# The first layer's mixing on TensorE: eight groups written out, or a loop over them

### What is the reference?

```python
x = x + _L0_conv_ref(_gn(x), L0_conv_w1, L0_conv_w2)
x = x + _L1_conv_ref(_gn(x), L1_conv_w_re, L1_conv_w_im, L1_conv_idx0, L1_conv_idx1)
```

```python
oc1 = jnp.einsum('bxyi,ioxy->bxyo', x_ft[:, :M1, :M2, :], w1)
oc2 = jnp.einsum('bxyi,ioxy->bxyo', x_ft[:, -M1:, :M2, :], w2)
```

### Which lines change?

TensorE's Python loop over the groups becomes a loop that the engine runs, whose counter `g` is a register: the program holds the instructions of one group in place of eight. The awaited values are then worked out from the register. A new semaphore `go` is incremented after the four waits that come before each block of matmuls; nothing waits on it.

```diff
+        go = sem("go")
...
-                for g in range(NGX):
+                with pe.Fori(0, NGX) as g:
                     for half in range(2):
                         pe.wait_ge(xn_pos[half], g + 1)
                         pe.wait_ge(xn_neg[half], g + 1)
...
                             pe.wait_ge(y_saved[hk], g + 1)
                             pe.wait_ge(wo_ready[hk], 2 * g + 2)
+
+                            pe.sem_inc(go, 1)
                             dst = bank(4 + hk).rearrange("p (r y b) -> p r y b", r=2, b=B)
```

### What does the profiler show before the change?

How to read it: one execution, slowest core, us unless ns; L and a number is a source line. 1 busy time by engine, 2 the same in 40 slices (tenths; PEclk the granted TensorE clock), 3 DMA queues, 4 the chain that set the end, 5 groups by cost and what they waited for, 6 DMA issues and landing times. The chain is left out here.

```text
span 1304.9 us, 31849 instructions
## 1 busy us (share of the span) xinstructions
PE 1213.7 (93%) x13232; PEld 752.3 (58%) x13232; DVE 789.6 (61%) x1020; ACT 505.9 (39%) x783; POOL 530.1 (41%) x492
## 2 busy tenths in 40 slices
PE   4999999999999799965799999999999999999994
PEld 2665666566566599965665555455555545555441
DVE  5887786778676676778534444545445454454543
ACT  1444444444444598850334233142332414324210
POOL 6877777777775398871211011110201112011000
PEclk9999999999999899997999999999999999999997
DMA  9989888988887266726638999999999999999997
GB/s 366 350 329 345 329 324 330 340 314 349 330 339 207 51 124 125 132 41 181 179 118 345 425 418 426 426 423 426 428 424 423 426 425 429 422 426 424 417 427 309
DMA packets 148009, 426.45 MB, mean 327 GB/s; under 512 B 98304, under 2 KB 98432, under 8 KB 131504
## 3 DMA queue, kind: packets, MB, share of 16 engines
q1 hardware_dynamic: 138272, 288.71, 59.7%
q0 software_dynamic: 9616, 135.88, 25.2%
HBM read 290.35 MB, written 134.22 MB: 325 GB/s over the span
## 5 line engine op out<-in xcount | busy, mean ns | idle before, releaser
L1237 PE MATMUL ps<-work_mem,ct 128*128 128x512 f32 x1024 | 478.8, 606 | 7.0 <-DVE right_mem L1293 4.0
L683 DVE BATCH_NORM_STATS2 right_mem<-work_mem 128x512 f32 (+1 forms) x512 | 307.0, 679 | 102.1 <-DMA work_mem<-x 101.6
L1237 PEld LDWEIGHTS ps<-work_mem,ct 128*128 128x128 f32 x1024 | 182.6, 190 | 197.6 <-issue 142.9
L1293 DVE TENSOR_TENSOR right_mem<-ps,right_mem 128x1024 f32<-128x1024 f32 x128 | 156.4, 1224 | 224.3 <-PE ps L1237 163.9
L1264 ACT COPY work_mem<-ps 128x512 f32<-128x512 f32 x256 | 137.4, 589 | 352.5 <-PE ps L1222 352.4
L515 PE MATMUL ps<-work_mem,ct 128*32 128x512 f32 x1024 | 247.8, 604 | 0.0
L1293 DVE TENSOR_TENSOR left_mem<-ps,left_mem 128x1024 f32<-128x1024 f32 x128 | 156.6, 1224 | 108.3 <-PE ps L1237 103.6
L1222 PEld LDWEIGHTS ps<-ct,work_mem 64*128 64x128 f32 x2048 | 126.2, 190 | 94.9 <-issue 94.7
L473 POOL TENSOR_TENSOR right_mem<-work_mem 128x1024 f32<-128x1024 f32 x64 | 153.1, 2392 | 63.8 <-PE ps L523 46.5
L473 POOL TENSOR_TENSOR ct<-work_mem 128x1024 f32<-128x1024 f32 x64 | 153.4, 2396 | 39.4 <-PE ps L523 39.0
L1222 PE MATMUL ps<-ct,work_mem 64*128 64x128 f32 x2048 | 150.1, 287 | 3.0 <-ACTq L942 2.7
(11 more groups left out here) (125 smaller groups left out, 1170.5 us busy)
## 6 DMA issues: line engine op xcount, KB each, us to landing
work_mem<-x SPq DMA_DIRECT2D x128, 1024.0 KB, 9.0
left_mem<-x POOLq DMA_DIRECT2D x32, 2048.0 KB, 14.5
right_mem<-x POOLq DMA_DIRECT2D x32, 2048.0 KB, 14.9
out<-left_mem SPq DMA_DIRECT2D x32, 2048.0 KB, 15.5
out<-right_mem SPq DMA_DIRECT2D x32, 2048.0 KB, 13.0
work_mem<-w SPq DMA_DIRECT2D x64, 256.0 KB, 4.9
work_mem<-v SPq DMA_DIRECT2D x40, 64.0 KB, 2.3
spec_mem<-idx POOLq DMA_DIRECT2D x2, 207.5 KB, 4.9
```

The lines of the kernel that those rows point to most:

```text
L683: last = nc.vector.bn_stats(bn[:, 4 * i + 2 * k + wh, 6 * g:6 * g + 6], xr[:, 2 * wh:2 * wh + 2, :, CG * g:CG * g + CG])
L1237: last = nc.tensor.matmul(bank(2 * (e % 2) + d), bh[:, P * t:P * t + P], uu[:, 1024 * j + 512 * d:1024 * j + 512 * d + 512], start=True, s ...
L1293: nc.vector.tensor_tensor(piece, bank(2 * (e % 2), 2), piece, ALU.add).then_inc(y_taken[e % 2], 1)
```

### How long did it take before?

| | |
|---|---|
| time, median of 3 runs | 1310.77 us (1310.47 to 1310.98) |
| the profiled execution, its own time | 1306.77 us |
| its span in the trace | 1304.9 us |
| TensorE busy | 1213.7 us (93% of the span) |
| mixing matmuls, line 804 | 4096 in the trace, 124.8 us busy, from 444.8 to 577.0 us |
| their weight loads | 4096 in the trace, 122.9 us busy |
| instructions in the trace | 31849 |

### What was predicted before the run?

The prediction took TensorE to bound the first layer's mixing. From 1310.8 us it added 16 us for branch fetches and 2 us for register work, and took off 2 us of old pauses: 1327 us, range 1304 to 1346.

### Did it help?

Run time went down by 0.9%.

The changed kernel takes 1300.57 us (median of 4, 1297.83 to 1302.27) beside 1310.88 us before (1310.47 to 1311.2): ratio 0.991, 95% interval 0.9882 to 0.9937. It is 0.9% faster, a small difference but clear of the noise; 1327 us had been forecast, and the range began at 1304.

A forecast was written before the change was run, and what follows sets the result against it.

The forecast's parts named there:

- TensorE bounds the stage, and what it loses passes to the end: First layer's mixing: other engines wait for TensorE, busy 17.72 of 18.00 us from 458 to 476 us, so it has no slack.
- The old pauses are late packets: TensorE's 13 "issue" pauses in the mixing, 7.4 us in all, were thought to be instruction packets that came late.
- The count of packets: The mixing stage's 8192 instructions were said to fill about 29 packets of 16 KB, one loop pass about 3.7.
- At a backward branch nothing can have been fetched ahead if earlier packets are gone: At each of the loop's seven backward branches TensorE waits for a whole fetch, estimated at 2.3 us; 16 us in all.
- the 2 us for work on registers: Register work in TensorE's loop, guessed at 0.3 us a pass, adds 2 us.
- The forecast's other term: A few of TensorE's old pauses in the mixing go, saving 1 to 2 us.
- The rival, 1304 us: The loop's body, about 60 KB, stays in TensorE's store; branches cost nothing, seven eighths of 7.4 us go; chance about a fifth.

### Why was the prediction wrong?

**The main cause.** The kernel became faster because the loop's body stays in TensorE's store of instructions. Before, the stage's code arrived in 32 packets of 256 instructions, some of them late beside bursts of weight loads, and TensorE, which bounds the stage, stood still 13 times for 7.4 us. After, it stood once, for 0.9 us, in the first pass; 28 packets fewer were fetched (78 for 106), and the stage, from the first to the last of its mixing matmuls, took 124.2 us for 132.4. Three runs show each part: with a body of two groups, which did not stay, the kernel was 1.2% slower than before; with the weight loads of groups 1 to 7 left out, code written out had no pause and gained 1.0%, without any loop; with both the loop and no such loads it gained 0.9%, with a stage of 123.9 us for 121.8 written out, so the pauses were all that the loop had to give.

**TensorE bounds the stage, and what it loses passes to the end: right in the main.** With the loads of groups 1 to 7 left out, the stage was 13.6 us shorter than in a written-out run on the same chip, and the kernel 13.5 us faster. How much is given back behind the stage is told below.

**The old pauses are late packets: right.** They lie 256 instructions, or a multiple, apart, not at the semaphore waits, and each of the 13 ends 1.3 to 1.6 us after a packet has landed; adding the increments of the unread semaphore to the written-out code left the time as it was (ratio 1.0001). The count of packets was off: the forecast had about 29 for the stage and 3.7 for a pass, the trace shows 32 and a little over four. No term of the sum hung on it.

**"At a backward branch nothing can have been fetched ahead if earlier packets are gone": the step that failed.** The forecast took them to be gone, and charged each of the seven branches a whole fetch, 2.3 us, 16 us in all. The condition did not hold. A body of 1024 matmuls and weight loads, with some instructions for waits, is still there at the branch, and 3633 matmuls in a row ran over all seven branches. So the 16 us for them, and the 2 us for work on registers, were some 1.5 us together: 0.2 us a branch more than the same place of written-out code. The forecast's other term falls with the same step: it let 1 to 2 us of the old pauses go, and 12 of the 13 went. Had the body been gone, the 2.3 us would have been too few: with two groups a pass, TensorE stood for 5.9, 4.5 and 4.1 us at the three branches, and some 2 us more went after each, while the granted clock was at 0.50.

The Trainium skill ("Runtime: NRT & Kernel Launch", Instruction fetch mechanics) gives TensorE a store of 2048 instructions filled in blocks of 256. The traces agree: 28 packets for 7168 instructions, a body of 1024 and a little stays, a body of 2048 and a little does not. The same section of the Trainium skill says that a taken branch out of a window of two blocks forces a fetch. Here the traces differ, since a branch back over four packets cost no pause, and the measurement decides; the section works the two out for 32 KiB, not for the 128 KiB that it gives TensorE.

**The rival, 1304 us: the right mechanism, given a fifth, and too small.** It counted seven eighths of the idle time that the trace shows, 6.5 us. But a pause costs more than its idle time, since matmuls of some 220 ns overlap and the last ones before a pause run out alone. At 29.3 ns each, as in the written-out run without the loads, the 3897 matmuls that stood behind 452 us in the kernel before take 114 us; they took 125 us, so the pauses cost 11 us, where 7.4 us show as idle. Of that, the loop keeps one pause (1.2 us by the same measure) and adds 0.2 us of its own work a pass, some 1.5 us (forecast: 0.3 us): 11 - 1.2 - 1.5 gives 8 us, and the stage shows 8.2. The range's lower end was that rival's time itself, with no room for its size to be off.

**From 8 us in the stage to 10 us between medians: not settled in full.** How many packets come late differs from run to run: two written-out traces have 7.4 us in 13 pauses and 9.2 us in 16. And the profiled execution before took 1306.77 us, 4 us under the median of the timed ones, so that trace is likely to show too little. The two profiled executions, before and after, differ by 4.5 us only: the stage after began 1.2 us later, and of the 7.0 us by which it ended earlier, 4.0 us were left at the first matmul of the inverse stage. Of the 3.0 us given back, 2.0 us are the wait of this matmul: it waited 2.7, 2.1 and 3.0 us in the traces of written-out code, 4.7, 3.9 and 3.9 us with the one-group loop. Why was not tried.

### What carries over to other kernels?

When an engine bounds a stage with many short instructions, count the pauses that wait for nothing, and see whether they lie a fixed number of instructions apart: then they are likely to be late code, and the times at which packets of instructions land, just before the pauses end or not, can tell. Here either fewer bytes of code or fewer transfers beside it removed them. A loop removes them if its body stays in the engine's store; on TensorE one group of 1024 instructions did, and twice that turned a gain of 0.9% into a loss of 1.2%. Keep such a body well below the size at which it must be fetched anew, and look at the packets of the instruction queue to see which of the two it is.

### What did the runs show of the hardware that was not expected?

- Code is fetched ahead well enough when the DMA engines are quiet: 4096 matmuls with as many weight loads, 121.8 us, no pause. Beside bursts of loads of 256 KB, some 200 GB/s in the busy stretches, 13 to 16 pauses of 0.2 to 1.2 us appear. A packet of instructions takes 1.14 us in either case; beside the loads it begins to move 0.7 to 2.6 us after TensorE has started on the packet before it, without them 0.1 to 0.8 us, and TensorE goes on no sooner than 1.2 us after it has landed.
- At a backward branch to code that is gone TensorE stood for 4.1 to 5.9 us beside such loads, and to code that is still there for about nothing: a whole pass of the loop, with its register work, costs 0.2 us more than the same code written out. After the long stands the granted clock was 0.50 for 2 to 6 us; over the pauses of 0.5 and 0.9 us between 486 and 500 us of the kernel before it was 1.00.
- The granted clock was 0.50 (1.2 of 2.4 GHz) as the mixing began, after TensorE had stood idle for 5.4 us, and full from 452 us on in the same traces; when it rose in between differed from run to run. Up to 452 us the written-out code without loads did 152 matmuls in 6.0 us, the loop without loads 111 in 5.4 us; at 29.3 ns each they would have taken 4.5 and 3.3 us, so this start cost 1.5 and 2.1 us.
